# A fifth early unit, another order of the first steps, and the recurrence's products split between VectorE and GpSimd

## The chip, the cores and the metric

The kernel runs on one core of a Trainium2 chip. It is one program: SyncE's queue issues all DMAs, TensorE (PE) multiplies, VectorE (DVE), ScalarE (ACT) and GpSimd (POOL) do the rest, and the engines meet at semaphores. The metric is the time of the device for one execution, in microseconds (us).

## The reference

The input is x of 8 x 256 x 512 (batch, time, features), a context of the same shape and a mask. For each of the 8 batches two layers are computed, all in float32.

The first layer is a recurrent one. x is normalised and mixed with its row before it; from this come, through five mixes ("spreads" V, K, W, R, G) and five projections, the values v, the keys k, the decays w (two small matrices, dw1 and dw2, and two exponentials), the receptance r and the gate g. For each of 32 heads a state S of 16 x 16 runs through time, with u a fixed factor:

    out_t[d] = sum over k of r_t[k] * (u[k] * k_t[k] * v_t[d] + S[k, d])
    S[k, d]  = k_t[k] * v_t[d] + w_t[k] * S[k, d]

The part with u is called the bonus. The output is normalised by head, gated and projected, x is added, and a feed-forward part (xk, xr, relu squared, sigmoid) follows. The second layer is attention: its queries are the first layer's output, its keys and values come from the context (8 key-value heads of 16, each for 4 query heads), with softmax, an output projection and a last normalisation.

## The kernel before

Time lies along the free dimension and 128 features along the partitions. The states of a batch are cut into **16 units** (`UNITS`): unit u holds the states of chunk c = u % 4 of the features for the four value columns of quarter q = u // 4. A unit passes through one of four buffers AB (`NAB`), 128 x 4 x 256: SyncE loads v, repeated over the partitions, from DRAM scratch (`unit_in`, L210, 512 KB; it waits until `red` of the unit four before); an engine multiplies by k (`product`, GpSimd, L466); VectorE runs four scans (`recurrence`, L845) and multiplies by r (`times_r`, L859); TensorE sums over k (`reduce`, L1217). ScalarE puts the state before time 0 into column 0 (`initial`, L605). `collect` (L870) adds four reduced units to att_fm. `bonus_in` and `bonus_out` (L877, L883) and TensorE's `bonus` (L1206) make the bonus.

Attention of a batch is cut into 16 rounds j (2 query tiles x 8 key-value heads) of four heads. TensorE writes scores (`scores`, L1231), VectorE adds the mask and finds each row's maximum (`largest`, L888, four instructions of L906), ScalarE takes exp (`exps`, L620), TensorE transposes (L1258), ScalarE copies (`turned`, L639), TensorE sums over four rounds (`sums`, L1268). Every fourth round the sums are turned and divided (L919 and L920).

The order of work is written by hand. The whole is a software pipeline of batches with three letters: a the batch before, n the next, m the one after. For each batch b there are two stages:

- **The loop.** The steps i = 0 to 11 hold the units K0 + i = 4 to 15 of batch b. `TICKS[i]` names the attention rounds of batch a in a step, `PIECES[i]` the spreads (sp..) and projections (p.., dw1, dw2) and gates (gta, gtb) of batch n.
- **The tail.** The head norm, output projection and feed-forward of b; the norm and first mix of m; and, in between, the units 0 to 3 of batch n.

Each engine takes its own instructions strictly in order. So a wait in one of them holds all that comes behind it on that engine. GpSimd makes all 128 products, two units ahead (`ahead`, L476), and adds xn to each spread (`piece`, L464), the powers of the norms (`rsqrt`, L453), and the bias (`bias_in`, L486). ScalarE's step begins with `next_initial` (L651), which waits for the load of a unit; the rounds' exps and the copies of the projections stand behind it. TensorE's step is: first round, reduce of the unit before, pieces, (in step 0) the bonus, other rounds. After the last batch (b = 7), attention for it runs alone.

SyncE's list is in one order too: L336 to L419. In the tail it issues the loads of the next batch's units 3, 4, 5 and 6 (`following`, L225), then writes the queries out and, as the next loop begins, reads them back in eight pieces (`queries_in`, L321), then x again, a weight and unit 7.

## Time and profile before

| what | value |
|---|---|
| median of 3 runs | 1616.79 us (1613.2 to 1627.9) |
| the profiled execution | 1609.11 us |
| its span | 1607.3 us |
| PE busy | 1245.0 us, 77% |
| DVE busy | 1204.4 us, 75% |
| ACT busy | 582.1 us, 36% |
| POOL busy | 465.0 us, 29% |
| mean granted TensorE clock | 0.901 |
| moved by DMA | 215.98 MB, 134 GB/s |

The busy shares are means over stages with different limits. The span has a start (to about 85 us), the loop of batch 0 without attention, six periods of about 180.5 us (loop and tail of batches 1 to 6), the loop and tail of batch 7, and the attention of the last batch alone (from about 1502 us).

### The profile page before, as it was taken

The page shows a single profiled execution, that of the slowest core. Times are in us where ns is not written, and L with a number is a line of the kernel's source. Part 1 is how long each engine was busy: PE and PEld are TensorE (multiplying, and loading weights), DVE is VectorE, ACT ScalarE, POOL GpSimd, SP SyncE. Part 2 cuts the span into 40 slices and gives each one's busy share as a digit, 9 for nine tenths or more (in the row PEclk, how much of TensorE's full clock was granted, in tenths as well). Part 3 has the DMA queues.
Part 4 walks back from the last instruction along what each step waited for, and adds up shares of the span by engine and source line. Part 5 has one row for each costly group of instructions (what it writes and reads, how often), then busy time and mean ns, then how long its engine had stood idle before and what let it go on. Part 6 is the DMA issues. An engine that isn't in the chain of part 4 may idle for free.

```text
span 1607.3 us, 17733 instructions
## 1 busy us (share of the span) xinstructions
PE 1245.0 (77%) x6144; PEld 812.6 (51%) x6144; DVE 1204.4 (75%) x2409; ACT 582.1 (36%) x1198; POOL 465.0 (29%) x231
## 2 busy tenths in 40 slices
PE   6757479778987789678987789778987786569465
PEld 5535256455565556455565556455565553345242
DVE  4758966689777988789777987789777996695243
ACT  1201122365216531365216531365216531363173
POOL 3333422323233332423233332423233331230000
PEclk9978789899999899899999999899999898589888
DMA  7533566833884376833884376834884377524410
GB/s 278 151 106 91 128 142 148 167 98 101 195 179 137 76 170 173 185 97 102 194 176 139 77 177 167 185 94 104 192 169 150 74 162 183 118 73 101 78 26 14
DMA packets 80953, 215.98 MB, mean 134 GB/s; under 512 B 8544, under 2 KB 47840, under 8 KB 70368
## 3 DMA queue, kind: packets, MB, share of 16 engines
q1 hardware_dynamic: 80864, 214.84, 56.2%
q8 instruction: 49, 0.80, 0.2%
q14 instruction: 40, 0.33, 0.1%
HBM read 194.90 MB, written 19.92 MB: 134 GB/s over the span
## 4 chain that ended last, share of the span: by engine, by line
PE 46%; DVE 21%; issue 15%; DMA 10%; ACT 5%; SPq 2%; POOL 1%; DVEq 0%; POOLq 0%
PE ps L1108 13%; PE ps L1101 12%; DVE AB L855 10%; DMA AB<-v_scratch 9%; PE ps L1258 4%; DVE SM L906 4%; PE ps L1284 3%; DVE AB L867 2%; PE ps L1143 2%; ACT SM L628 2%; PE ps L1227 2%; PE ps L1245 1%; ACT PT L639 1%; PE ps L1113 1%; PE ps L1134 1%
## 5 line engine op out<-in xcount | busy, mean ns | idle before, releaser
L473 POOL TENSOR_TENSOR AB<-AB,kT 128x1020 f32<-128x1020 f32 x128 | 311.1, 2433 | 590.0 <-DVE AB L867 329.3
L855 DVE TENSOR_TENSOR_SCAN AB<-wT,s,AB 128x255 f32<-128x255 f32 x512 | 461.8, 962 | 5.3 <-POOL AB L473 4.1
L1101 PE MATMUL ps<-X,ring 128*128 128x256 f32 x1024 | 256.8, 411 | 25.1 <-POOL X L464 25.1
L906 DVE CUSTOM_DVE_ANT_0 SM<-ps,mask_t 128x256 f32<-128x256 f32 x512 | 185.1, 416 | 119.7 <-PE ps L1245 119.7
L628 ACT ACTIVATE SM<-SM,nmax 128x256 f32<-128x256 f32 x512 | 218.5, 499 | 103.9 <-DVE nmax L906 103.4
L1101 PEld LDWEIGHTS ps<-X,ring 128*128 128x128 f32 x1024 | 208.0, 207 | 76.6 <-POOL X L464 30.6
L1258 PE MATMUL ps<-ident,SM 128*128 128x128 f32 x1024 | 153.3, 299 | 89.3 <-ACT PT L639 71.3
L1258 PEld LDWEIGHTS ps<-ident,SM 128*128 128x128 f32 x1024 | 126.4, 154 | 135.7 <-ACT SM L628 72.5
L1245 PE MATMUL ps<-K,Q 128*128 128x512 f32 x256 | 115.7, 520 | 98.0 <-issue 57.5
L1108 PE MATMUL ps<-ring,SM 128*128 128x512 f32 x384 | 172.7, 600 | 14.8 <-DVE SM L982 13.6
L464 POOL TENSOR_TENSOR X<-X,xnT_t 128x1024 f32<-128x1024 f32 x40 | 95.4, 2384 | 266.7 <-DVE X L816 266.7
L867 DVE TENSOR_TENSOR AB<-AB,rT 128x1024 f32<-128x1024 f32 x128 | 159.1, 1243 | 10.2 <-ACT AB L612 4.4
L1227 PE MATMUL ps<-AB,pick 128*32 128x256 f32 x1024 | 89.0, 424 | 62.0 <-DVE AB L867 31.2
L639 ACT COPY PT<-ps 128x1024 f32<-128x1024 f32 x128 | 127.8, 999 | 21.5 <-PE ps L1258 21.5
L1101 PE MATMUL ps<-SM,ring 128*128 128x256 f32 x512 | 116.1, 386 | 9.4 <-issue 7.7
L1108 PEld LDWEIGHTS ps<-ring,SM 128*128 128x128 f32 x384 | 71.8, 191 | 98.1 <-issue 96.0
L1101 PEld LDWEIGHTS ps<-SM,ring 128*128 128x128 f32 x512 | 98.0, 193 | 29.0 <-issue 15.7
L816 DVE TENSOR_TENSOR X<-ps,sx_t 128x1024 f32<-128x1024 f32 x40 | 48.9, 1222 | 85.1 <-PE ps L1143 85.1
L1245 PEld LDWEIGHTS ps<-K,Q 128*128 128x128 f32 x256 | 48.5, 219 | 123.0 <-DVE nmax L906 61.9
L453 POOL TENSOR_TENSOR rs<-ve,half 128x1 f32<-128x1 f32 (+1 forms) x40 | 32.5, 814 | 262.4 <-DVE ve L1009 134.0
L1227 PEld LDWEIGHTS ps<-AB,pick 128*32 128x32 f32 x1024 | 24.2, 113 | 122.6 <-issue 76.2
L1143 PE MATMUL ps<-th_t,mw 128*128 128x256 f32 x320 | 79.3, 391 | 2.9 <-DVE X L816 1.3
(118 smaller groups left out, 1296.4 us busy)
## 6 DMA issues: line engine op xcount, KB each, us to landing
AB<-v_scratch SPq DMA_DIRECT2D x128, 512.0 KB
Q<-q_scratch SPq DMA_DIRECT2D x64, 256.0 KB, 13.1
x_in_t<-in_x SPq DMA_DIRECT2D x16, 512.0 KB, 15.7
ring<-in_WkT SPq DMA_DIRECT2D x8, 1024.0 KB, 10.7
ring<-in_WrT SPq DMA_DIRECT2D x8, 1024.0 KB, 10.1
ring<-in_WgT SPq DMA_DIRECT2D x8, 1024.0 KB, 7.6
ring<-in_WoT SPq DMA_DIRECT2D x8, 1024.0 KB, 19.2
ring<-in_fWkT SPq DMA_DIRECT2D x8, 1024.0 KB, 5.3
```

The source lines that it names most:

```text
L473: gp.tensor_tensor(ab, ab, kT[b % 2][:, c:c + 1, 0:T - 1].to_broadcast([P, DH, T - 1]), ALU.mult).then_inc(sem["kv"], 1)
L628: ins = sc.activation(SM[:, (j + 1) % 2, h, :], SM[:, (j + 1) % 2, h, :], ACT.Exp, scale=-1.0, bias=nmax[:, j % 2, h:h + 1])
L639: sc.copy(PT[(j - 1) % NPT][:], fm["B"]).then_inc(sem["pt"], 1)
L855: ins = vv.tensor_tensor_scan(state, wT[b % 2][:, c, 0:T - 1], state, s0[:, b % 2, c, q * DH + k:q * DH + k + 1], ALU.mult, ALU.add)
L867: vv.tensor_tensor(state, state, rT[b % 2][:, c:c + 1, :].to_broadcast([P, DH, T]), ALU.mult).then_inc(sem["y"], 1)
L906: ins = vv.tensor_tensor_reduce(out=SM[:, (j + 1) % 2, h, :], in0=sps, in1=mask[:, j // KVH, :], scale=-1.0, scalar=3.0e38, op0=ALU.add, o ...
L1101: ins = mm(out[:, c, :], w[:, k, c * P:(c + 1) * P], x[:, k, :], start=(k == 0), stop=(k == C - 1))
L1108: ins = mm(out[:, i, :], x[:, k, i * P:(i + 1) * P], w[:, k, :], start=(k == 0), stop=(k == C - 1))
L1143: ins = mm(fm["C"][:, c, :], mw2[:, SLOT[s], c * P:(c + 1) * P], th[:, STREAM[s][0], :], start=True, stop=True)
L1227: ins = mm(ps[j * H:(j + 1) * H, 4, 0:T], pick[:, c, 0:H], AB[:, (b * UNITS + u) % NAB, j, :], start=(c == 0), stop=(c == C - 1))
L1245: mm(tm["A"][:, h, :], Q4[:, 2 * kv + h, qt * P:(qt + 1) * P], K4[:, kv, :, :].rearrange("p a t -> p (a t)"), start=True, stop=True).then_ ...
L1258: ins = nc.tensor.transpose(tm["B"][:, t, h * P:(h + 1) * P], SM[:, j % 2, h, t * P:(t + 1) * P], ident[:])
```

## The change

- `K0` is 5: the tail holds the units 0 to 4 of the next batch, the loop has 11 steps with the units 5 to 15. `TICKS` begins in step 3 and goes in twos and threes.
- The products: VectorE makes them, except those of the units 8 to 14 of the batches 1 to 7 (`POOLED`, 49 of 128), which GpSimd makes in the unit's own step, as soon as `times_r` of the unit before is done. VectorE's product of unit u + 1 stands directly behind the scans of unit u.
- In a loop's step VectorE takes two rounds of maxima ahead of the scans (before: one ahead, one behind them).
- In each of the first three steps the spread stands ahead of the projection; the bonus stands between the first spread and pV, its input goes to T2 and not to att_fm, and `bonus_out` is done in step 1. TensorE reduces the units 4 and 5 behind the spread W of step 1.
- In the tail: `times_r(n, 3)`, the scans of unit 4 and the product of unit 5 stand ahead of VectorE's copy into T1; reduce of unit 3 stands ahead of the spread V; `times_r(n, 4)` ahead of the last norm. SyncE issues the load of unit 7 ahead of `queries_out`.
- dw1 is padded with zeros to 128 columns. `centre_state` moves to step 6. The squares of ScalarE and the values written out wait for `scan` where they waited for `kv`.

```diff
-K0 = 4
+K0 = 5
-TICKS = [[], [], [0], [1, 2], [3, 4], [5, 6], [7, 8], [9, 10], [11, 12], [13, 14], [15, 16], [17, 18, 19]]
+TICKS = [[], [], [], [0, 1], [2, 3], [4, 5], [6, 7, 8], [9, 10], [11, 12, 13], [14, 15], [16, 17, 18, 19]]
-PIECES = [["pV", "spK"], ["pK", "spW"], ["dw1", "spR", "dw2"], [], ["pRa"], ["pRb"], [], ["spG"], [], ["pGa"], ["pGb", "gta"], ["gtb"]]
+PIECES = [["spK", "bonus", "pV"], ["spW", "pK"], ["spR", "dw1", "dw2"], ["pRa"], ["pRb"], ["spG"], [], ["pGa"], [], ["pGb"],
+          ["gta", "gtb"]]
+POOLED = [(b, u) for b in range(1, B) for u in range(8, UNITS - 1)]
+OWN = [(b, u) for b in range(B) for u in range(UNITS) if (b, u) not in POOLED]
-        dw1 = sb("dw1", [P, C, DEC])
+        dw1 = sb("dw1", [P, C, P])
...
 SyncE, tail
                 freed("fWvT", b)
+                if n is not None:
+                    following(n, 4)
                 queries_out(b)
...
 GpSimd
-                if u == 0:
-                    pool.wait_ge(sem["proj"], count("proj", b, PROJ["pK"]))
+                if past("y", b, u):
+                    pool.wait_ge(sem["y"], count("y", b, u))
...
             def loop(b, a, n):
                 for i in range(STEPS):
+                    if (b, K0 + i) in POOLED:
+                        product(b, K0 + i)
                     if n is not None:
                         for name in PIECES[i]:
                             piece(n, name)
-                    if past("y", b, K0 + i + 1):
-                        pool.wait_ge(sem["y"], count("y", b, K0 + i + 1))
-                    ahead(b, K0 + i)
                     if i == 8 and a is not None:
                         bias_in(a)
 (all other calls of ahead and product on GpSimd are removed)
...
 ScalarE
-                act.wait_ge(sem["kv"], count("kv", b, UNITS))
+                act.wait_ge(sem["scan"], count("scan", b, UNITS))
...
 tail, at its end
+                if n is not None:
+                    initial(n, 5)
...
 VectorE
+            def product(b, u):
+                c, n = u % C, b * UNITS + u
+                dve.wait_ge(sem[f"vb{n % NAB}_in"], 16 * (n // NAB + 1))
+                if u == 0:
+                    dve.wait_ge(sem["proj"], count("proj", b, PROJ["pK"]))
+                ab = AB[:, n % NAB, :, 1:T]
+                vv.tensor_tensor(ab, ab, kT[b % 2][:, c:c + 1, 0:T - 1].to_broadcast([P, DH, T - 1]),
+                                 ALU.mult).then_inc(sem["kv"], 1)
+            def next_product(b, u):
+                b, u = (b, u + 1) if u + 1 < UNITS else (b + 1, 0)
+                if (b, u) in OWN:
+                    product(b, u)
 recurrence(b, u)
-                dve.wait_ge(sem["kv"], n + 1)
+                if (b, u) in POOLED:
+                    dve.wait_ge(sem["kvp"], POOLED.index((b, u)) + 1)
+                else:
+                    dve.wait_ge(sem["kv"], OWN.index((b, u)) + 1)
...
                 ins.then_inc(sem["scan"], 1)
+                next_product(b, u)
 loop
-                    for j in ticks[0:1]:
+                    if i == 1:
+                        bonus_out(b)
+                        collect(b, 0)
+                    for j in ticks[0:2]:
                         largest(a, j)
-                    if u >= C and u % C == 1:
+                    if u > C + 1 and u % C == 1:
                         collect(b, u // C - 1)
                     recurrence(b, u)
-                    for j in ticks[1:2]:
+                    for j in ticks[2:3]:
                         largest(a, j)
                     times_r(b, u)
-                    if i == 0:
-                        bonus_out(b)
-                    for j in ticks[2:]:
+                    for j in ticks[3:]:
                         largest(a, j)
...
 tail, behind the res of the feed-forward
+                if n is not None:
+                    times_r(n, 3)
+                    recurrence(n, 4)
                 dve.wait_ge(sem["x2T_ps"], count("x2T_ps", b, 1))
                 vv.tensor_copy(T1[:, C // 2:C, :], fm["A"][:, C // 2:C, :]).then_inc(sem["x2T_high"], 1)
                 if m is not None:
                     piece(m, "spV")
                 if n is not None:
-                    times_r(n, 3)
+                    times_r(n, 4)
...
 TensorE, loop
-                    reduce(b, u - 1)
-                    if n is not None:
-                        for name in PIECES[i]:
+                    if i > 1:
+                        reduce(b, u - 1)
+                    for name in PIECES[i]:
+                        if name == "bonus":
+                            bonus(b)
+                        elif n is not None:
                             piece(n, name)
-                    if i == 0:
-                        bonus(b)
+                        if name == "spW":
+                            reduce(b, u - 2)
+                            reduce(b, u - 1)
 TensorE, tail
                 ins.then_inc(sem["x2T_ps"], 1)
+                if n is not None:
+                    reduce(n, 3)
```

## Rows read from the trace of the kernel before

**Rows 1.** The page: groups by line; busy, mean ns, idle before and releaser.
```profile
L473 POOL TENSOR_TENSOR AB<-AB,kT 128x1020 f32<-128x1020 f32 x128 | 311.1, 2433 | 590.0 <-DVE AB L867 329.3
L855 DVE TENSOR_TENSOR_SCAN AB<-wT,s,AB 128x255 f32<-128x255 f32 x512 | 461.8, 962 | 5.3 <-POOL AB L473 4.1
L867 DVE TENSOR_TENSOR AB<-AB,rT 128x1024 f32<-128x1024 f32 x128 | 159.1, 1243 | 10.2 <-ACT AB L612 4.4
...
L464 POOL TENSOR_TENSOR X<-X,xnT_t 128x1024 f32<-128x1024 f32 x40 | 95.4, 2384 | 266.7 <-DVE X L816 266.7
```

**Rows 2.** The page: the chain that ended last, shares of the span by engine.
```profile
PE 46%; DVE 21%; issue 15%; DMA 10%; ACT 5%; SPq 2%; POOL 1%; DVEq 0%; POOLq 0%
```

**Rows 3.** Stage windows: batch 2's tail and batch 3's loop; PE, PEld, DVE, ACT, POOL.
```profile
572.00:633.00 61.00, 58.88 (x250) 36.43 (x249) 50.21 (x85) 17.20 (x35) 17.12 (x10) 1.00 0.71 169
633.00:753.00 120.00, 92.46 (x524) 62.83 (x523) 98.67 (x218) 55.46 (x114) 39.94 (x17) 0.91 0.57 135
636.00:666.00 30.00, 23.25 (x94) 16.07 (x93) 19.96 (x26) 2.12 (x3) 7.02 (x3) 0.83 1.10 204
675.30:750.50 75.20, 59.02 (x384) 38.40 (x383) 66.49 (x171) 46.88 (x95) 26.36 (x12) 0.93 0.33 88
```

**Rows 4.** Timeline of VectorE and GpSimd, loop of batch 3: start, duration, instruction.
```profile
687.25 2.37 POOL L473 TENSOR_TENSOR AB<-AB,kT 128x1020 f32<-128x1020 f32 x1 [6.84 <-DVE AB L867]
688.37 0.42 DVE L906 CUSTOM_DVE_ANT_0 SM<-ps,mask_t 128x256 f32<-128x256 f32 x1
...
700.00 2.66 DVE L855 TENSOR_TENSOR_SCAN AB<-wT,s,AB 128x255 f32<-128x255 f32 x4
...
716.93 2.36 POOL L473 TENSOR_TENSOR AB<-AB,kT 128x1020 f32<-128x1020 f32 x1
717.03 4.72 DVE L855 TENSOR_TENSOR_SCAN AB<-wT,s,AB 128x255 f32<-128x255 f32 x4
```

**Rows 5.** View of the product's line L473: least, median, longest of its durations in ns.
```profile
L473 POOL TENSOR_TENSOR AB<-AB,kT x128: 2332/2357/3323, 45.7 to 1440.2; 128x1020 f32<-128x1020 f32 x128
```

**Rows 6.** The chain in order of time, from the queries to the first rounds.
```profile
644.70 22.41 DMA AB<-v_scratch
...
667.23 1.70 ACT SM L628 x4
...
674.04 1.06 PE ps L1258 x8
```

**Rows 7.** Timeline of GpSimd: the product that waits for unit 8's load.
```profile
674.15 2.38 POOL L473 TENSOR_TENSOR AB<-AB,kT 128x1020 f32<-128x1020 f32 x1 [2.43 <-DMA AB<-v_scratch]
```

**Rows 8.** Timelines of batch 3's tail: VectorE and TensorE around the queries.
```profile
798.21 0.69 DVE L1044 SCALAR_TENSOR_TENSOR res<-rT,res 128x512 f32<-128x512 f32 x1
801.67 0.69 DVE L1047 COPY SM<-ps 128x512 f32<-128x512 f32 x1 [2.76 <-PE ps L1113]
803.20 7.07 PE L1101 MATMUL ps<-SM,ring 128*128 128x256 f32 x32
```

**Rows 9.** Timeline of VectorE, batch 3's loop: the third round's maxima, the last collect.
```profile
675.37 0.42 DVE L906 CUSTOM_DVE_ANT_0 SM<-ps,mask_t 128x256 f32<-128x256 f32 x1 [1.19 <-PE ps L1245]
...
750.12 0.42 DVE L875 TENSOR_TENSOR att_fm<-ps,att_fm 128x256 f32<-128x256 f32 x1
```

**Rows 10.** Timelines of batch 0: GpSimd's wait for unit 3's load, then VectorE.
```profile
78.21 2.34 POOL L473 TENSOR_TENSOR AB<-AB,kT 128x1020 f32<-128x1020 f32 x1 [14.33 <-DMA AB<-v_scratch]
...
113.75 1.23 DVE L885 TENSOR_TENSOR att_fm<-ps,vT 128x1024 f32<-128x1024 f32 x1 [15.37 <-PE ps L1214]
116.35 6.51 DVE L855 TENSOR_TENSOR_SCAN AB<-wT,s,AB 128x255 f32<-128x255 f32 x4
201.18 0.42 DVE L875 TENSOR_TENSOR att_fm<-ps,att_fm 128x256 f32<-128x256 f32 x1 [0.61 <-PE ps L1227]
```

**Rows 11.** Timeline of VectorE, batch 7: its wait for the queries, and its last collect.
```profile
1378.34 0.42 DVE L906 CUSTOM_DVE_ANT_0 SM<-ps,mask_t 128x256 f32<-128x256 f32 x1 [13.99 <-PE ps L1245]
1452.97 0.41 DVE L875 TENSOR_TENSOR att_fm<-ps,att_fm 128x256 f32<-128x256 f32 x1
```

47 lines of the change are left out of this document (17 added, 30 removed).

## The prediction, made before the change was run

> **What bounds the kernel now.** I read the page's groups by line first, then the chain, then the windows by stage, then the timelines of one period (batch 2's tail, batch 3's loop). The groups show where the moved work is: 128 products on GpSimd at 2433 ns, 512 scans at 962 ns, 128 multiplications by r at 1243 ns [rows 1]. The last one has the product's shape, so it is the product's price on VectorE; packed behind others it adds 1.14 us. The chain gives no single bound: TensorE 46%, VectorE 21%, DMA 10% [rows 2]. The windows say where each counts. A tail of 61 us has TensorE busy for 58.9 at full clock: it is TensorE's. A loop of 120 us has VectorE busy for 98.7 and TensorE for 92.5, the clock at 0.91 of full [rows 3]. Inside the loop there are two parts. From 636 to 666 us the DMA engines are full (share 1.10), VectorE only 20 of 30 us [rows 3]: the queries, x, two weights and unit 7 go through at once, and the chain holds 22.4 us of waiting for unit 7's load, behind which ScalarE's first exp stands [rows 6]. From 675.3 to 750.5 DMA is light and VectorE has 66.5 of 75.2 us, TensorE 59.0 [rows 3]: mostly VectorE's.
>
> **The scans' stall.** Four scans take 2.66 us alone, 4.72 when GpSimd's product (2.36) begins 0.1 us earlier [rows 4]; the maxima keep their 0.42 us beside a product [rows 4]. All scans at 2.66 a unit would be 128 x 2.66 = 340 us against 461.8 [rows 1]: 121 us are stall.
>
> **The change part by part.**
>
> *Products moved.* 79 products come to VectorE: 79 x 1.14 = 90 us; 79 x 2.43 = 192 us leave GpSimd. The stall that goes is up to 121 us, less what GpSimd's other work still causes: its spread additions (2.4 us each, five a batch [rows 1]) and the bias. Some lie beside work on PSUM or beside waits; I keep 5 us a batch, so 80 of 121 go. VectorE's total is about unchanged, 10 us more. So it matters where each lies.
>
> *The tail, batches 1 to 6.* VectorE gets five products less one that is still in the loop's time (4 to 5.7 us), a scan group and one times_r (3.8). Cover: it has 50.2 of 61 busy [rows 3]. The products of units 1 and 2 lie at waits or behind slack of about 1 us. Those of units 3 and 4 stand ahead of the mix of m and of the feed-forward's result: 2.3 us. The result ended at 798.9 and TensorE transposes it at 800.6 [rows 8], so 0.6 to 1 us of it shows. Then the scans of unit 4 and the product of unit 5 stand ahead of the copy that the query projection waits for: 801.2 + times_r 1.14 + 2.66 + 1.14 = 806.3, copy 0.7, so TensorE begins at 807.0 and not at 803.2 [rows 8]. I take **+3.6 us** for the queries and all that hangs on them.
>
> *The head of the loop.* Bonus ahead of pV costs TensorE about 3.6 us of waiting and puts pV and pK 6 to 10 us later. They are covered: the next thing is dw2, whose input ScalarE makes behind the load wait. Unit 7 is loaded in the tail, from about 622 us. But ScalarE's exp of round 0 moves one step on, behind the load of unit 9. In the queue the bytes ahead of unit 9 are then those now ahead of unit 8, which landed at 674.1 [rows 7]. With 3.6 us of delay: 677.7. The exp takes 1.7, from the first transposes to the maxima it is 675.37 - 674.04 = 1.33 [rows 6, 9], semaphores and the state's copy some 0.4: round 2's maxima begin at **681.1** where they now begin at 675.4. By then unit 8 is finished, where now unit 7 is.
>
> *The rest of the loop.* From there VectorE has 14 rounds x 1.38 (four maxima, 0.345 from start to start) = 19.3, seven units x 3.8 = 26.6, four quarters of the output 2.4, spread G 1.1, gates 1.2, collects 1.0, centring 0.7, two products 2.3: 54.6 us, against 66.5 now [rows 3]. The differences: one unit less, no product beside the scans (about 7.4 us of stall in this batch), a centring that now stalls. Waits: a pair of maxima with TensorE's scores between them 0.5 x 7 = 3.5; GpSimd's product behind its own addition of spread G 1.3; one projection step 3.5; the last turn 0.7: 9 us, where there are 8.7 now. 681.1 + 63.6 = 744.7 against 750.1 [rows 9]: a gain of 5.4 us. I take back 2.4 for TensorE's half clock, which falls after waits and which I can't place (the clock stood at 0.93 of full here [rows 3]): **-3 us a batch**, six times -18. Ends: -7 (all counted) and +4 (the 3.6 kept, nothing gained).
>
> *Batch 0.* It has no attention. Now unit 5's scans begin at 116.35, 15.4 us having gone into a wait for the bonus, since GpSimd's products of units 4 and 5 wait for loads ahead of pV's spread; from there 11 units take 84.8 us, 7.7 each [rows 10], most of them stalled. After: 2.66 + 1.14 + 1.14 = 4.94 a unit. Against it: VectorE itself now waits for the loads, first unit 3's (to 78.2 us [rows 10], ahead of batch 1's mix, which began at 73.3: with the product about 6 us later). The bonus input I put at 105, pV and pK (9.8 and 9.4 us at the clock of this stage, each behind a spread of 1.9) then end at 118 and 131, and spread R is there at 134; then 8 units x 4.94 + 8 for additions' stalls and gates: 181.6, against 201.2 [rows 10]. Less 3 for what I can't see: **-17**. Ends -25 and -8.
>
> *Batch 7.* VectorE waits 14 us for the queries with units 4 and 5 done; from 1378.3 to 1453.0 it is full [rows 11]. After, units 5 to 7 lie in the wait, two units off the full part: 2 x 3.8, and some 6 us of stalls; against it 3.6 of delay and 3 for the exp behind unit 9: **-7**. Ends -11 and -1.
>
> *At no cost.* The wider dw1 (as many columns streamed); reduce 3 (moved, same count); load of unit 7 ahead of queries_out (its reduce is done before the queries are); squares waiting for the scans (collect 3 comes later anyway); GpSimd's remaining queue (29% busy). The last attention from 1502 us is untouched.
>
> **Sum.** -18 - 17 - 7 = -42. From the profiled 1609.1: 1567. The median of the runs is 7.7 above the profiled time, so 1575; I say **1573**.
>
> **Rivals.**
> - *B: the steady loops gain nothing.* Unit 9's load and the queries' delay take back what the stalls give, or TensorE becomes the bound (59.0 of 75.2 now [rows 3]). Only batches 0 and 7 count: -24, so 1593. For it: 63.6 us with 54.6 busy is a tighter VectorE than any stage now. Chance 0.17.
> - *C: the pooled products come late.* GpSimd starts one only when times_r before it is done; beside VectorE's two-input work it has taken up to 3.3 us [rows 5], and where a step has one round or TensorE's scores are late, the scans stand behind it, 0.5 to 1 us x 49 = 25 to 49. Then 1597 to 1620. For it: the order is product, wait, scan, with no lead. Against: two rounds are 2.76 us, the product 2.36. Chance 0.10.
> - *E: the move cancels out.* VectorE gets 90 us of products and loses 80 us of stall, in places where both count alike: nothing is gained, the time stays at the median, 1617. For it: the two sums are that near, and VectorE bounds most of the loop. Against: in batch 0 alone a unit falls from 5.9 (4.7 + 1.14, three of four units) to 4.94, and a unit of batches 1 to 7 that GpSimd serves pays no product. Chance 0.05. The Trainium skill (Perfetto Trace Analysis, "Optimizing Scalar/DVE Operations") warns of this case: the two engines share an SBUF read port, so moving operations between them might not help. By that rule the time would be E's; the scans' stall [rows 4] bears out the sharing, and the maxima beside a product [rows 4] show work that escapes it.
> - *D: slower, by the tail.* The place is VectorE's queue ahead of the copy for the query projection. If unit 5's load or reduce is late there, the product waits and everything behind it. It decides from about 8 us of delay in place of 3.6: then queries, unit 9, and round 0 are 4.5 more late, pK too, and the loop gives at most 5: +6 a batch, 36, less 20 from batches 0 and 7: 1633. Chance 0.11.
> - A: the forecast, 0.57, own range 1550 to 1592.
>
> **Range and chances.** About 1% can be told from no change here, that is 1600.6 and 1633.0. A lies whole below; of B two thirds, of C a third; E and the rest of both within; D above. Faster 0.57 + 0.12 + 0.03 = 0.72, same 0.17, slower 0.11. The range 1548 to 1610 holds A nearly whole, B, and half of C.
>
> **What would show it.** GpSimd's products 49 x about 2.36, VectorE's 79 x about 1.2; the scans' mean at 720 to 780 ns; VectorE busy about unchanged; the loop of a steady batch from 120 to about 113 us with the tail 61 to 65, the period 177.5; batch 0's last collect near 184; the query projection 3 to 4 us later in the tail; the first exp behind a load. Wrong would be: a period over 180, scans still near 900 ns, or VectorE waiting for GpSimd in most pooled steps.

## The result, and the profile after

The changed kernel takes 1603.02 us (median of 14 runs, 1598.64 to 1613.49) against 1617.22 for the kernel before on the same chips (14 runs): a ratio of 0.992, 95% interval 0.989 to 0.994. The forecast was 1573. The gain is real and a third of what was forecast. By its number it lies between rival B (1593) and the middle of rival C (1597 to 1620); by what the stages show, it is B, in which only the batches at the two ends gain. The profiled execution took 1601.03 us, its span is 1598.9 us, the mean granted clock 0.894 (before 0.901).

The page after: first the busy times by engine, then the chain's shares by engine, then groups by line (busy, mean ns | idle time before and its releaser). They answer to [rows 1, 2].

```profile
PE 1250.0 (78%) x6144; PEld 817.8 (51%) x6144; DVE 1164.8 (73%) x2488; ACT 580.6 (36%) x1198; POOL 270.1 (17%) x152
...
PE 41%; DVE 20%; issue 17%; DMA 14%; ACT 4%; POOL 3%; SPq 0%; POOLq 0%; DVEq 0%
...
L861 DVE TENSOR_TENSOR_SCAN AB<-wT,s,AB 128x255 f32<-128x255 f32 x512 | 364.2, 773 | 12.6 <-POOL AB L479 10.6
L915 DVE CUSTOM_DVE_ANT_0 SM<-ps,mask_t 128x256 f32<-128x256 f32 x512 | 185.4, 420 | 198.2 <-PE ps L1261 198.0
...
L479 POOL TENSOR_TENSOR AB<-AB,kT 128x1020 f32<-128x1020 f32 x49 | 115.5, 2358 | 356.2 <-DVE AB L874 261.4
...
L839 DVE TENSOR_TENSOR AB<-AB,kT 128x1020 f32<-128x1020 f32 x79 | 94.5, 1196 | 12.9 <-DMA AB<-v_scratch 12.9
```

The moved work is priced as forecast: 79 products at 1196 ns on VectorE, 49 at 2358 ns on GpSimd, the scans down from 962 to 773 ns. They give back 98 us of stall, and VectorE is busy 40 us less. The maxima now wait 198 us for TensorE's scores (before 119.7). Of these 78 us more, 59 lie in the heads of the six loops with attention, between the queries and the first exp (69.9 in place of 11.2), and 18 in their rounds (71.2 in place of 52.7).

**Where in the span.** The marks are the low part of the queries on VectorE (the end of a tail) and the head norm's reciprocal (the end of a loop). Span, after minus before, in us:

| stretch | before | after | difference | forecast |
|---|---|---|---|---|
| start and batch 0, to the first queries | 269.1 | 247.8 | -21.3 | -17 |
| six loops with attention (mean) | 122.1 | 120.6 | -8.7 in all | -39.6 |
| five tails with a batch to come (mean) | 59.1 | 61.8 | +13.7 in all | +18 |
| the tail of batch 6 | 54.4 | 62.7 | +8.2 | +3.6 |
| loop and tail of batch 7 | 158.9 | 155.2 | -3.7 | -7 |
| last attention | 97.0 | 100.4 | +3.4 | 0 |

The forecast's -39.6 are its -3 a batch less the 3.6 of the tail, six times. Batch 0 and the tails in sum come out near their terms. The loops don't: 1.45 us each in place of 6.6. The differences add up to -8.4 us, where the medians differ by 14.2: the trace of the kernel before is of an execution 8 us below its median, that of the kernel after of one 2 us below. So a loop's figure from two traces can be off by about 1 us.

Stage windows of the kernel after, columns as in [rows 3]: batch 2's tail, batch 3's loop, and the loop's part from the first exp to the last collect.

```profile
553.29:614.82 61.53, 57.82 (x231) 34.23 (x229) 52.77 (x92) 16.07 (x35) 7.37 (x6) 0.97 0.67 159
614.82:734.46 119.64, 95.52 (x540) 66.91 (x541) 91.12 (x220) 56.26 (x117) 27.87 (x12) 0.89 0.57 139
656.30:730.85 74.55, 60.98 (x383) 39.99 (x380) 61.33 (x176) 49.33 (x102) 18.65 (x8) 0.91 0.34 90
```

In the loop VectorE has 91.1 us of work where it had 98.7 [rows 3], and the loop is hardly shorter: most of what VectorE saved has become waiting. TensorE's work is the same, at a lower granted clock (0.89 against 0.91).

**The head of the loop** in batch 3. Timelines of ScalarE, TensorE and VectorE (start, us, instruction, idle before and releaser); queries' low part at 614.82.

```profile
649.38 0.20 ACT L597 COPY AB<-s 128x4 f32<-128x4 f32 x1 [9.42 <-DMA AB<-v_scratch]
649.48 0.37 ACT L570 ACTIVATE hid_t<-ps 64x256 f32<-64x256 f32 x1
...
649.90 3.71 PE L1204 MATMUL ps<-hid_t,dw 128*128 128x256 f32 x8 [6.78 <-ACT hid_t L570]
653.12 0.96 PE L1261 MATMUL ps<-K,Q 128*128 128x512 f32 x2
653.65 1.57 ACT L576 ACTIVATE wT<-ps,vec 128x256 f32<-128x256 f32 x4 [3.81 <-PE ps L1204]
653.88 0.42 DVE L915 CUSTOM_DVE_ANT_0 SM<-ps,mask_t 128x256 f32<-128x256 f32 x1 [11.22 <-PE ps L1261]
...
656.22 0.18 ACT L597 COPY AB<-s 128x4 f32<-128x4 f32 x1
...
656.30 3.30 ACT L613 ACTIVATE SM<-SM,nmax 128x256 f32<-128x256 f32 x8
...
661.27 0.42 DVE L915 CUSTOM_DVE_ANT_0 SM<-ps,mask_t 128x256 f32<-128x256 f32 x1 [0.63 <-PE ps L1261]
```

ScalarE's copy of unit 8's first state waits for unit 8's load, 34.6 us behind the queries. Everything of step 2 stands behind it on ScalarE: the tanh of dw1, so TensorE's dw2 (6.8 us idle, then 3.71 us at a granted clock of 0.53, where the kernel before took 1.99 at 1.00), so the first scores, the decays, and the first exp at +41.5. Unit 9's load is not waited for: its copy, at 656.22, has no idle time before it. It is the same in the other five loops with attention.

### The profile page after: what moved, and what is told of

It is laid out like the page before. It is cut to its first block, busy times and chain, and to the rows that moved or that the text cites. A ratio compares the mean times of both kernels' runs of the same rounds, so it can differ in the third digit from the quotient of the medians.

```text
span 1598.9 us, 17680 instructions
## 1 busy us (share of the span) xinstructions
PE 1250.0 (78%) x6144; PEld 817.8 (51%) x6144; DVE 1164.8 (73%) x2488; ACT 580.6 (36%) x1198; POOL 270.1 (17%) x152
## 4 chain that ended last, share of the span: by engine, by line
PE 41%; DVE 20%; issue 17%; DMA 14%; ACT 4%; POOL 3%; SPq 0%; POOLq 0%; DVEq 0%
PE ps L1117 12%; PE ps L1124 10%; DMA AB<-v_scratch 10%; DVE AB L861 6%; PE ps L1274 4%; PE ps L1300 3%; DVE SM L915 3%; DMA x_in_t<-in_x 3%; DVE AB L874 2%; PE ps L1243 2%; ACT PT L624 2%; POOL AB L479 2%; PE ps L1261 2%; PE ps L1204 2%; PE ps L1230 1%
## 5 line engine op out<-in xcount | busy, mean ns | idle before, releaser
L861 DVE TENSOR_TENSOR_SCAN AB<-wT,s,AB 128x255 f32<-128x255 f32 x512 | 364.2, 773 | 12.6 <-POOL AB L479 10.6
L915 DVE CUSTOM_DVE_ANT_0 SM<-ps,mask_t 128x256 f32<-128x256 f32 x512 | 185.4, 420 | 198.2 <-PE ps L1261 198.0
L1117 PE MATMUL ps<-X,ring 128*128 128x256 f32 x1024 | 246.2, 399 | 4.7 <-POOL X L470 4.7
L1117 PEld LDWEIGHTS ps<-X,ring 128*128 128x128 f32 x1024 | 202.5, 201 | 51.2 <-issue 16.5
L1274 PE MATMUL ps<-ident,SM 128*128 128x128 f32 x1024 | 148.6, 292 | 68.4 <-ACT PT L624 62.7
L1124 PE MATMUL ps<-ring,SM 128*128 128x512 f32 x384 | 185.5, 637 | 18.4 <-DVE SM L992 17.2
L1274 PEld LDWEIGHTS ps<-ident,SM 128*128 128x128 f32 x1024 | 122.1, 150 | 120.2 <-issue 64.1
L479 POOL TENSOR_TENSOR AB<-AB,kT 128x1020 f32<-128x1020 f32 x49 | 115.5, 2358 | 356.2 <-DVE AB L874 261.4
L1261 PE MATMUL ps<-K,Q 128*128 128x512 f32 x256 | 113.0, 509 | 56.7 <-issue 36.0
L1124 PEld LDWEIGHTS ps<-ring,SM 128*128 128x128 f32 x384 | 76.2, 203 | 110.1 <-issue 108.4
L1243 PE MATMUL ps<-AB,pick 128*32 128x256 f32 x1024 | 84.6, 411 | 60.5 <-DVE AB L874 30.8
L1117 PE MATMUL ps<-SM,ring 128*128 128x256 f32 x512 | 118.5, 391 | 13.1 <-issue 7.7
L839 DVE TENSOR_TENSOR AB<-AB,kT 128x1020 f32<-128x1020 f32 x79 | 94.5, 1196 | 12.9 <-DMA AB<-v_scratch 12.9
## 6 DMA issues: line engine op xcount, KB each, us to landing
Q<-q_scratch SPq DMA_DIRECT2D x64, 256.0 KB, 13.1
```

What stands on the lines that cost most here:

```text
L479: gp.tensor_tensor(ab, ab, kT[b % 2][:, c:c + 1, 0:T - 1].to_broadcast([P, DH, T - 1]), ALU.mult).then_inc(sem["kvp"], 1)
L861: ins = vv.tensor_tensor_scan(state, wT[b % 2][:, c, 0:T - 1], state, s0[:, b % 2, c, q * DH + k:q * DH + k + 1], ALU.mult, ALU.add)
L915: ins = vv.tensor_tensor_reduce(out=SM[:, (j + 1) % 2, h, :], in0=sps, in1=mask[:, j // KVH, :], scale=-1.0, scalar=3.0e38, op0=ALU.add, o ...
L1117: ins = mm(out[:, c, :], w[:, k, c * P:(c + 1) * P], x[:, k, :], start=(k == 0), stop=(k == C - 1))
L1124: ins = mm(out[:, i, :], x[:, k, i * P:(i + 1) * P], w[:, k, :], start=(k == 0), stop=(k == C - 1))
L1243: ins = mm(ps[j * H:(j + 1) * H, 4, 0:T], pick[:, c, 0:H], AB[:, (b * UNITS + u) % NAB, j, :], start=(c == 0), stop=(c == C - 1))
```

## The experiments

Each kernel is the kernel after with the edit shown, unless it says otherwise. The columns: q0 is the first queries' low part; exp the mean time from a queries' low part to the first exp, rounds from there to the last collect (both over six loops); tail the mean of five, tail 6 that of batch 6. The ratio is to the kernel before on the same chip. The stage columns are of one profiled execution each. The two traces of the same kernel, late_copies and late_again, differ by 2.6 us in q0 and by 0.3 to 0.5 in the means, and the first exp, with nothing changed ahead of it, comes at 41.4 to 43.6 us in after, half_scans and half_proj. Where stages and times disagree, the times decide.

| kernel | us | ratio, 95% | q0 | exp | rounds | tail | tail 6 |
|---|---|---|---|---|---|---|---|
| before | 1617.2 | | 269.1 | 35.3 | 82.9 | 59.1 | 54.4 |
| after | 1603.0 | 0.989 to 0.994 | 247.8 | 41.4 | 75.2 | 61.8 | 62.7 |
| b0_vector (of before) | 1607.0 | 0.991 to 0.996 | 262.8 | 35.0 | 84.3 | 59.1 | 54.4 |
| old_order | 1606.1 | 0.991 to 0.997 | 251.5 | 43.2 | 74.2 | 61.6 | 62.8 |
| hid_first | 1597.1 | 0.983 to 0.989 | 247.7 | 43.0 | 73.7 | 61.6 | 62.8 |
| copy_first | 1599.0 | 0.985 to 0.991 | 249.6 | 42.2 | 75.5 | 62.4 | 56.4 |
| one_ahead | 1590.5 | 0.980 to 0.986 | 245.8 | 42.9 | 72.9 | 61.7 | 61.0 |
| half_scans | 1576.1 | 0.972 to 0.979 | 245.1 | 42.2 | 71.5 | 61.8 | 62.9 |
| half_proj | 1573.7 | 0.971 to 0.979 | 247.2 | 43.6 | 68.8 | 62.0 | 62.6 |
| all_vector | 1596.2 | 0.983 to 0.990 | 245.5 | 42.5 | 74.2 | 61.8 | 65.2 |
| centre_2 | 1584.2 | 0.976 to 0.984 | 249.7 | 43.7 | 71.5 | 61.7 | 62.6 |
| late_alone | 1576.0 | 0.969 to 0.976 | 249.0 | 37.0 | 76.3 | 61.8 | 62.8 |
| late_copies | 1549.9 | 0.957 to 0.965 | 247.6 | 35.5 | 72.5 | 61.9 | 62.8 |
| late_again | 1551.1 | 0.956 to 0.962 | 250.2 | 35.8 | 73.0 | 61.6 | 62.9 |
| late_tail | 1570.2 | 0.960 to 0.975 | 251.5 | 35.2 | 73.8 | 65.4 | 58.3 |
| combo2 | 1584.5 | 0.978 to 0.984 | 248.8 | 36.1 | 78.4 | 61.9 | 61.4 |
| late_vector | 1622.5 | 1.003 to 1.006 | 250.0 | 41.9 | 77.3 | 61.8 | 62.0 |
| before_late (of before) | 1617.8 | 0.997 to 1.004 | 270.5 | 28.8 | 91.8 | 59.1 | 54.4 |

### Batch 0: the products or the order

**b0_vector**, the kernel before with batch 0's products on VectorE, each behind the scans of the unit before:

```diff
+                if b == 0 and u + 1 < UNITS:
+                    product(b, u + 1)
```

> The kernel before, with one part of the change alone: VectorE makes the 16 products of batch 0, GpSimd those of the other batches, order and K0 as before. Theory (batch 0 gave all of the gain): in the traces the changed kernel's batch 0 ends 21.3 us earlier (q_lo of batch 0 at 247.8 against 269.1); this kernel should take 12 to 22 us of that, the periods of batches 1 to 6 staying at 180.5 to 182, the whole 1597 to 1605. Rival (batch 0's gain needs the fifth early unit and the new piece order): under 8 us gained.

Batch 0 became 6.3 us shorter of the 21.3: the rival's side (under 8). The products alone are less than a third; the theory's 12 to 22 was a miss.

**old_order**, the first three steps in the order before:

```diff
-PIECES = [["spK", "bonus", "pV"], ["spW", "pK"], ["spR", "dw1", "dw2"], ...
+PIECES = [["pV", "spK", "bonus"], ["pK", "spW"], ["dw1", "spR", "dw2"], ...
```

> The kernel after, with the first three steps in the old order: projection V ahead of spread K, with the bonus behind the spread; projection K ahead of spread W; dw1 ahead of spread R. Only TensorE's, VectorE's and ScalarE's order within these steps changes. Theory: the new order of these steps is what gave batch 0 the 15 us that VectorE's products (b0_vector) did not give there, since no engine waits for the bonus behind the projection; undone, batch 0's last output is 8 to 15 us later and the steady periods are the same or 1 us better (dw1 no longer behind spread R), so 1605 to 1617. Rival: batch 0's gain comes from the fifth early unit alone; then batch 0 keeps its 21 us and the time is within 4 us of the kernel after's 1603.

Batch 0 lost 3.7 us, less than the theory's 8 to 15; the time, 3 us above the kernel after, lies in the ranges of both. The 3.7 is hardly above what single traces differ by: batch 0, unchanged, takes 245.1 to 247.8 us in half_scans, half_proj, all_vector and the kernel after. What is left of the 21.3, 11.3 us, must go with the fifth early unit and what moved with it; this rest was not isolated.

### What holds the first exp

**hid_first**, step 2's pieces ahead of the next unit's state copy on ScalarE:

```diff
+                    if n is not None and i == 2:
+                        for name in PIECES[i]:
+                            piece(n, name)
                     next_initial(b, u)
```

> The changed kernel, but in step 2 ScalarE does its pieces (the tanh of dw1, the two exponentials of dw2) ahead of the state's copy that waits for unit 8's load. Theory (the first exp is held by unit 8's load, then tanh, dw2 on TensorE and the two exponentials, one behind the other, 6.9 us, and not by unit 9's load, as the prediction said): the first exp comes 4 to 6.5 us earlier than 41.5 us behind q_lo, the loop of batches 1 to 6 gets 3 to 6 us shorter, the whole 18 to 36 us less than the changed kernel. Rival 1 (unit 9's load binds next): the exp moves under 2 us. Rival 2 (the exp is earlier but VectorE or TensorE bind the rest): exp 5 us earlier, loop under 2 us shorter.

The time fell by 6 us and not by the theory's 18 to 36, and not through the exp, which came no earlier: rival 1. ScalarE's timeline of this kernel (queries at 610.48):

```profile
645.90 0.20 ACT L597 COPY AB<-s 128x4 f32<-128x4 f32 x1 [1.56 <-DMA AB<-v_scratch]
654.25 0.20 ACT L597 COPY AB<-s 128x4 f32<-128x4 f32 x1 [8.14 <-DMA AB<-v_scratch]
654.35 2.10 ACT L613 ACTIVATE SM<-SM,nmax 128x256 f32<-128x256 f32 x5
```

With the decay's chain out of the way the next copy waits for unit 9, 43.8 us behind the queries. Two holds end within 2.5 us of each other; taking away one shows the other. (In the kernel after, unit 9's load had landed by +41.4. Here SyncE issues the load behind it at +34.1 and not at +41.7, so it runs beside unit 9's; that this is why unit 9's lands later was not tested.) Both holds hang on one thing, the copies' place ahead of the exps.

**late_copies** takes both away: `next_initial` at the end of ScalarE's step, and `centre_state` in step 2.

```diff
-                    next_initial(b, u)
 ...(ScalarE's pieces and rounds of the step)
+                    next_initial(b, u)
-                    if n is not None and i == 6:
+                    if n is not None and i == 2:
                         centre_state(n)
```

> The changed kernel, but ScalarE puts the next unit's state in place at the end of each step, not at its beginning, so that neither the tanh of dw1 nor the exps of rounds 0 and 1 stand behind the load of unit 9; and the centring of the state stands in step 2, beside no product of GpSimd. Theory (two chains end at the first exp: unit 8's load with dw1's and dw2's functions behind it at 41.5 us behind q_lo, and unit 9's load at 43.9, which is why moving the functions alone did not bring the first exp forward): first exp at 34 to 37 us behind q_lo, loop 4 to 7 us shorter, the whole 25 to 45 us less than the changed kernel. Rival (VectorE's product and scans of unit 9, which need the same load, take its place): first exp early, loop under 2 us shorter, whole within 12 us.

1549.9 us, 53 below the kernel after and 64 below the kernel before on its chip: it beats both, and by more than the theory's 25 to 45. **late_again** is the same kernel on another chip:

> late_copies once more, unchanged, on one chip with centre_2 and all_vector, since late_tail (1570, with one run of 1552) and late_alone (1576) ran on another chip and are to be compared with it. Theory: 1545 to 1560 again, ratio to the kernel before 0.958 to 0.966, so the edit of centre_state is worth 20 us or more on top of the late copies. Rival: this kernel varies with the chip or the run, and the median lies nearer to late_alone's, 1562 to 1575.

1551.1 us: it stands. **late_alone** has only the copies moved, **centre_2** only `centre_state`:

> The kernel after, with one edit: ScalarE's next_initial (the copy of the next unit's first state, which waits for that unit's load) stands at the end of its step and not at the head. centre_state stays in step 6. It splits the two edits of late_copies (1549.9 us). Theory: the copy's place ahead of the pieces and exps is all of the loss, since it alone held dw1, dw2 and the first exp behind unit 8's and unit 9's loads; then the first exp comes 35.5 us behind the queries' low part as in late_copies and the time is 1546 to 1556. Rival: centre_state in step 2, which took the 2.3 us instruction off the busy rounds, carries a good part (2.3 us a batch and the stall in one round, 16 us in all): then 1562 to 1572.

> The kernel after with one edit: centre_state in step 2 and not in step 6. Its fourth instruction's partner, a VectorE operation on 128x4 elements, takes 2.35 us in step 6, beside GpSimd's work, and the scores of that step are then waited for 4.4 us. With late_copies and late_alone it gives all four combinations of the two edits. Theory: the two edits act on different stretches and add up: late_copies without this edit was 26 us slower, so this edit alone gives 20 to 28 us, 1575 to 1583. Rival: it only pays where the first exps come early; while they wait for a load the head of the loop takes back what the rounds gain, and the time is 1594 to 1604.

The copies alone give 27 us (mostly 4.4 us a loop at the first exp), `centre_state` alone 19 (3.1 us a loop by the time; its rounds are 3.7 shorter, the first exp 2.2 later), both together 53. late_alone's theory, that the copies are all of it, fell, and its time is 4 us above the rival's range too; centre_2's, that the two about add up, holds (46 against 53; its own time was 1 us outside the range given). Why one short instruction is worth that much the timelines say, first of the kernel after, then of all_vector (no product on GpSimd), one_ahead and centre_2:

```profile
689.62 2.34 POOL L479 TENSOR_TENSOR AB<-AB,kT 128x1020 f32<-128x1020 f32 x1 [5.34 <-DVE AB L874]
...
689.64 2.35 DVE L828 TENSOR_SCALAR mean<-mean 128x4 f32<-128x4 f32 x1
...
703.66 0.42 DVE L915 CUSTOM_DVE_ANT_0 SM<-ps,mask_t 128x256 f32<-128x256 f32 x1 [4.42 <-PE ps L1261]
```

```profile
688.53 0.17 DVE L828 TENSOR_SCALAR mean<-mean 128x4 f32<-128x4 f32 x1
```

```profile
681.03 2.36 POOL L479 TENSOR_TENSOR AB<-AB,kT 128x1020 f32<-128x1020 f32 x1 [5.97 <-DVE AB L874]
682.42 0.99 DVE L828 TENSOR_SCALAR mean<-mean 128x4 f32<-128x4 f32 x1
```

```profile
641.99 2.16 POOL L470 TENSOR_TENSOR X<-X,xnT_t 128x1024 f32<-128x1024 f32 x1 [7.67 <-DVE X L803]
642.07 2.11 DVE L828 TENSOR_SCALAR mean<-mean 128x4 f32<-128x4 f32 x1
```

Four elements a partition take 2.35 us when GpSimd's product begins 0.02 us before, 0.99 when it begins 1.39 us before, and 0.17 with nothing of GpSimd beside them. A round's maxima stand behind it, then the scores, transposes and sums that hang on them. centre_2 and late_copies don't take the stall away: in step 2 the line still takes 2.11 us, beside GpSimd's addition to spread R. They take it to a place where no round stands behind it.

**before_late** makes the same move of the copies in the kernel before.

> The kernel before (products on GpSimd, four early units), with ScalarE's next_initial at the end of each step. Theory: in that kernel the first exp stood 35.3 us behind the queries' low part, behind the queries' own way through the DMA queue or behind unit 7's load at nearly the same time, so moving the copy gives 0 to 1.5 us a batch, 1608 to 1617: the copy's place only hurts in the changed kernel, where one more unit stands in front. Rival: the loads' waits hold the exps in the kernel before as well (22 us of the chain waited for unit 7's load), and the gain is 4 us a batch or more, 1590 or less; then late_copies' gain has little to do with the change under study.

No change (0.997 to 1.004), as the theory's time said, though not by its mechanism: the first exp came 6.5 us earlier (28.8 against 35.3), and the rounds took 8.9 us longer. In the kernel before, an earlier exp only waited further on; that VectorE's queue is what it waited for fits its 72.8 us of work in 82.9 us of rounds, but was not tested there. So the copies' place became a cost through the change under study.

### What sets the rounds

**half_proj**, the four projections of r and g sum two of four chunks for batches 2 to 7 (half of their sum is left out), and **half_scans**, the scans of the pooled units run over 127 of 255 columns (the rest is left out):

```diff
-                    for k in range(C):
+                    for k in range(K):          # K = 2 for pRa, pRb, pGa, pGb of n >= 2
```

```diff
-                    state = AB[:, n % NAB, k, 1:T]
+                    end = T // 2 if (b, u) in POOLED else T
+                    state = AB[:, n % NAB, k, 1:end]
```

> The changed kernel, but the projections of r and g for batches 2 to 7 add up two of their four chunks (half of these products is left out): 1.8 us less of TensorE in each of four steps, 7.3 us a batch, in the loops of batches 1 to 6. Theory (the rounds' chain through TensorE holds the loop): the stretch from first exp to last collect falls by 4 to 7 us a batch, the whole 24 to 42 us less than the changed kernel. Rival (VectorE's work sets it): under 2 us a batch, under 12 us in all.

> The changed kernel, but the scans of the units 8 to 14 of batches 1 to 7 run over the first 127 columns only (the recurrence of these units is left out from there on): about 1.3 us less of VectorE a unit, 9 us a batch. Theory now (from the first exp to the last collect the loop is held by the chain of the attention rounds through TensorE, ScalarE and VectorE, in which the projections stand; attention alone needs some 60 us after the last batch): the 75 us fall by 1 to 4 us, VectorE's waits for scores grow by 5 to 8 us a batch, the whole 10 to 25 us less than the changed kernel. Rival (the prediction's reading: VectorE's work sets this stretch): it falls by 7 to 9 us a batch, the whole 50 to 60 us less.

half_proj takes 7.3 us from TensorE in each loop (at full clock) and the rounds shrink by 6.4, but the first exp comes 2.2 us later; by the time, 29.3 us over six loops, it is 4.9 us a loop. half_scans takes 7.5 us from VectorE in each loop (its scans fall from 364.2 to 311.4 us in all) and the rounds shrink by 3.7. The whole falls by 27.0 us, above the theory's 10 to 25 and half of the rival's 50 to 60. Of this batch 7 gives 7.9 alone: its loop falls from 102.2 to 94.3 us, VectorE's work in it by 7.6. There, with no projections in the loop, VectorE's time counts in full. The six loops are left with 19 us, 3.2 of 7.5 each.

**all_vector**: `POOLED = []`, no product on GpSimd.

> The kernel after with no product on GpSimd: VectorE makes all 128. It puts 49 x 1.14 = 56 us on VectorE, 8 us a batch, and takes away the waits for GpSimd's product (10.6 us in the whole kernel) and what GpSimd's products stall. Theory: the rounds' stretch waits for TensorE and not for VectorE (198 us of waits for scores), so most of the 8 us a batch lies in those waits: 1603 to 1625. Rival: VectorE's time counts in full, as my sum had it: 7 x 8 less 10 to 15, so 1644 to 1650.

VectorE gets the products, 8 us a loop, and the kernel is 7 us faster, below even the theory's 1603 to 1625; the rounds are 1.0 us shorter. Two things of GpSimd's go with it: the stall of `centre_state` (2.2 us) and the waits for its products (1.2 us a loop). In the rounds of the six loops VectorE's work grows by 4.8 us in the mean (61.1 to 65.9), and its waits for scores shrink by 4.1 (11.9 to 7.8). How much of this is the centring's place and how much is products lying in waits was not separated. The three together, for the six loops: a microsecond of TensorE's projections counts for 0.7 (by the time) to 0.9 (in the rounds), one of VectorE's scans for 0.4 to 0.5. Neither engine sets the rounds alone, and VectorE's time does not count in full, as the prediction had it.

### What the pairs and GpSimd's product are worth

**one_ahead**, one round's maxima ahead of the scans and one behind, as before:

```diff
-                    for j in ticks[0:2]:
+                    for j in ticks[0:1]:
```

> The changed kernel, but with the maxima placed as before: one round ahead of the scans, one between scans and times_r. Theory (the pair covers GpSimd's product): the scans of the pooled units wait 1 to 1.5 us each for the product, 49 x 1.2 = 40 to 60 us more wait, the whole 15 to 50 us slower than the changed kernel. Rival (the pair costs as much as it covers, since VectorE waits for TensorE's scores between and ahead of the two: 198 us of such waits against 120 before): waits for scores fall by as much as the waits for products grow, the whole within 8 us.

12.5 us faster than the kernel after, where the theory had 15 to 50 slower and the rival no change. The waits for scores fall from 198.0 to 177.3 us and those for GpSimd's products grow from 10.6 to 27.4, so in waits the rival's exchange is there. But the edit also moved the centring against GpSimd's product, and its line takes 0.99 us in place of 2.35 in each of the six loops. That is 8 us of VectorE's time in the middle of the rounds, and this alone may be the gain; that the pairs cost anything here is not shown. **combo2** is one_ahead on top of late_copies:

> late_copies and, with it, the maxima placed as before the change (one round ahead of the scans, one behind them). If the two gains are separate (12.5 us of the placement, 25 to 45 us of the copies), 1548 to 1565; if both take the same wait, no better than the better of the two alone.

Now, with the centring out of the rounds in both kernels, the same edit costs 34.6 us, and the 1548 to 1565 of two separate gains are missed. VectorE's timeline (queries at 611.15):

```profile
648.80 2.67 DVE L861 TENSOR_TENSOR_SCAN AB<-wT,s,AB 128x255 f32<-128x255 f32 x4 [5.89 <-POOL AB L479]
```

and in the whole kernel the scans wait 72.6 us for GpSimd's products, against 41.2 in late_copies and 10.6 after. Here the pair covers a good part of GpSimd's product.

**late_vector** is late_copies with `POOLED = []`.

> late_copies (1549.9 and 1551.1 us) with no product on GpSimd, as in all_vector: VectorE makes all 128. In late_copies the scans wait 41 us for GpSimd's products, and VectorE would get 49 x 1.14 = 56 us. Theory: with the copies late as without, the rounds' stretch is bound by TensorE's chain of rounds and projections, so the 56 us lie mostly in waits for scores (119 us) and the 41 us go: 1538 to 1556. Rival: with the head of the loop repaired VectorE is near its limit (60 of 73 us busy in the stretch), 8 us a batch count against 6 of waits for GpSimd and the queue's room is used up: 1560 to 1580.

1622.5 us, 72.6 above late_copies and outside both expectations. The same edit had given 7 us in all_vector. VectorE's timeline, queries at 619.02:

```profile
654.70 1.22 DVE L839 TENSOR_TENSOR AB<-AB,kT 128x1020 f32<-128x1020 f32 x1 [14.18 <-DMA AB<-v_scratch]
...
658.35 2.11 DVE L828 TENSOR_SCALAR mean<-mean 128x4 f32<-128x4 f32 x1
...
660.76 0.42 DVE L915 CUSTOM_DVE_ANT_0 SM<-ps,mask_t 128x256 f32<-128x256 f32 x1
```

and GpSimd's product of the same unit in late_copies (queries at 595.00), with ScalarE's first exp:

```profile
630.49 0.20 ACT L597 COPY AB<-s 128x4 f32<-128x4 f32 x1 [2.77 <-DMA AB<-v_scratch]
630.59 1.70 ACT L613 ACTIVATE SM<-SM,nmax 128x256 f32<-128x256 f32 x4
```

```profile
630.53 2.36 POOL L479 TENSOR_TENSOR AB<-AB,kT 128x1020 f32<-128x1020 f32 x1 [6.19 <-DMA AB<-v_scratch]
```

Unit 8's load lands 34.6 to 35.7 us behind the queries in all three of these loops. The question is what stands behind the instruction that waits for it. In the kernel after it is ScalarE's copy, with the decay's chain behind, and by it the first scores. In late_vector it is VectorE's product (14.2 us), with the centring (2.11 us, beside GpSimd's addition) and the first maxima behind, at +41.7. In late_copies ScalarE's copy waits as well and the first exp starts right behind it, at +35.6, but decays, scores and maxima are done by then, and GpSimd's product holds up no other engine's round. The later head is 6.4 of the 11.2 us that a loop of late_vector loses. The other 4.8 lie in its rounds (77.3 against 72.5), where VectorE has 67.1 us of work in place of 57.6 and 6.6 us less of waits. Why the products lay in waits in all_vector and only partly do here was not followed up.

### The tail

**copy_first**, the scans of unit 4 behind the copy for the query projection:

```diff
-                    recurrence(n, 4)
                 dve.wait_ge(sem["x2T_ps"], count("x2T_ps", b, 1))
 ...(the copy, spV of m)
+                    recurrence(n, 4)
```

> The changed kernel, but in the tail VectorE's copy for the query projection and spread V's product stand ahead of the scans of unit 4 and the product of unit 5. Theory (these 3.8 us ahead of the copy are the tail's +2.8 us and are the delay of the queries): the tail of batches 1 to 6 falls from 61.5-62.7 to 59-60 us, and the loop stays, so the whole is 12 to 18 us less than the changed kernel. Rival (the tail's delay is hidden by the loop's own wait for the loads, which then grows): tail shorter, loop longer by as much, whole within 4 us.

The five tails stay (62.4), that of batch 6 falls from 62.7 to 56.4, and the whole is 4 us less. So the copy is what delays the projection by more than 0.5 us only in batch 6. There TensorE waits for it and, after the wait, takes 9.71 us for the 32 matmuls that took 7.14 before. TensorE's timeline of the kernel after, at that place:

```profile
1330.89 9.71 PE L1117 MATMUL ps<-SM,ring 128*128 128x256 f32 x32 [3.75 <-DVE SM L1060]
```

In the other five TensorE has work of m in that place, and it waits at most 0.4 us for the copy (in three of them). In batch 3's tail the copy ends at 785.5, the projection starts at 786.15 and the mix of m ends just before it. VectorE and TensorE of batch 3's tail, which answer to [rows 8]:

```profile
784.83 0.68 DVE L1060 COPY SM<-ps 128x512 f32<-128x512 f32 x1
```

```profile
778.96 1.97 PE L1150 MATMUL ps<-X,mw 128*96 128x256 f32 x8
...
784.32 1.99 PE L1159 MATMUL ps<-th_t,mw 128*128 128x256 f32 x8
786.15 7.07 PE L1117 MATMUL ps<-SM,ring 128*128 128x256 f32 x32
```

There the projection starts 51.7 us into the tail (before 49.25). The delay came with the first mix of m (1.7 us late, behind VectorE's units 3 and 4) and reduce of unit 3 (0.6 us) on TensorE. **late_tail** puts both back, on top of late_copies:

```diff
-                if n is not None:
-                    times_r(n, 3)
-                    recurrence(n, 4)
 ...(the mix of m; the copy for the projection)
+                if n is not None:
+                    recurrence(n, 3)
 ...(spV of m)
+                    times_r(n, 3)
+                    recurrence(n, 4)
 and on TensorE reduce(n, 3) behind the query projection
```

> late_copies with the tail's order changed too: on VectorE the scans of unit 3 stand behind the feed-forward's result and the copy of its first half, the mix of m and the copy for the query projection ahead of times_r of unit 3 and the scans of unit 4; on TensorE reduce of unit 3 stands behind the query projection. It takes back what the fifth early unit put ahead of TensorE's chain in the tail: 1.7 us at the mix of m and 0.6 us at reduce. Theory: the tail falls from 61.9 to 59.5 us a batch, and since the queries, and with them everything in the next loop, hang on it, the time falls by 10 to 15 us against late_copies (1549.9), to 1535 to 1541. Rival: the units come later by what the tail saves, the head of the loop has unit 4's scans in its way, and the first rounds wait for them: within 4 us of late_copies.

Neither held: 1570.2, 20 us slower. The projection started 1.1 us earlier, but the queries' low part came at +65.4, behind VectorE's units and its last norm, where the unit's scans also stalled:

```profile
595.93 4.58 DVE L861 TENSOR_TENSOR_SCAN AB<-wT,s,AB 128x255 f32<-128x255 f32 x4
...
605.33 1.21 DVE L1068 TENSOR_TENSOR rT<-wT,kT 128x1024 fp32r<-128x1024 f32 x1
```

In this order VectorE has no room for five early units in the tail; only batch 6's (58.3 against 62.8) gained.

## Why the prediction was wrong

**The failed step is "The rest of the loop".** It took the stretch behind round 2's maxima as VectorE's, 54.6 us of work and 9 of waits, and gave back 2.4 for the clock: 66.0. It took 69.8 in the mean of the six loops (75.2 from the first exp, less the 5.4 from there to round 2's maxima), 69.2 in batch 3. By the terms: VectorE's work was 56.7, the 2.1 more being the centring; waits, with what the clock makes of them, were 13.1 in place of 11.4. With the 2.0 us by which the step from the exp to round 2 was too short, that is about the miss of a loop. Against the kernel before, the rest became 5 us shorter and the head, from the queries to round 2's maxima, 3.3 longer: this is the outcome of rival B (the head takes back what the stalls give), to which the prediction gave 0.17. Its two causes are shown by taking them away: the place of the copies (27 us) and that of the centring (19 us), together 53, more than the 30 by which the time missed the forecast.

That VectorE's time counts in full in the rounds was the premise under it, and it does not hold for the scans (half_scans 3.2 to 3.7 of 7.5 us a loop). Much of what it saves becomes waits for scores, in a chain that goes through TensorE's projections as well (half_proj 4.9 to 6.4 of 7.3). The windows spoke for that: TensorE had 59.0 of 75.2 us of work. A rough size of that chain could have been had from the kernel before. In its last attention, with no recurrence beside it, the 16 rounds go from ScalarE's first exp to TensorE's last turn; and a loop's rounds have four projections and seven reduces between them on TensorE. Timelines of the kernel before, ScalarE and TensorE:

```profile
1534.54 3.37 ACT L628 ACTIVATE SM<-SM,nmax 128x256 f32<-128x256 f32 x8 [24.28 <-DVE nmax L906]
```

```profile
683.15 3.72 PE L1101 MATMUL ps<-X,ring 128*128 128x256 f32 x16
...
1338.39 0.64 PE L1227 MATMUL ps<-AB,pick 128*32 128x256 f32 x8
...
1587.30 0.66 PE L1265 MATMUL ps<-ident,OT 128*128 128x128 f32 x4 [0.78 <-ACT OT L645]
```

1588.0 - 1534.5 = 53.4 us of rounds, 4 x 3.72 = 14.9, 7 x 0.64 = 4.5: 72.8 us, if all of TensorE's other work adds up, against 75.2 measured and 69.4 (3.4 and 66.0) forecast. It is an estimate and no floor: with all of TensorE's work in place the rounds took 71.5 us in centre_2 and in half_scans.

**The centring** was named as one "that now stalls", in the kernel before (2.29 us), and stood in the sum at 0.7 us, as if step 6 had nothing of GpSimd's beside it. GpSimd's product of unit 12 starts there: the three instructions took 2.8 us (689.40 to 692.19), in the middle of the rounds. Moved out of them it gives 3.1 us a loop by the time (centre_2), of the 5.1 that the loops missed.

**The head of the loop**: the first exp was put 41.6 us behind the queries and came at 41.4, for another reason than the one given. It was unit 8's load and the decay's chain behind the same copy, and not unit 9's load, which would have given 43 (hid_first). From the exp to round 2's maxima 3.4 us were forecast and 5.4 measured (5.0 in batch 3): the two rounds' exps go as one pair (3.30 us). The price of this head was in the sum, but as a fact to live with; that the order of one queue makes it, and that it is worth 27 us, was not seen.

**The tails**: 21.6 us forecast, 21.9 measured, by another way. The sum is right by luck: the copy was named as the cause (its start at 806.3 is 806.1 by its own terms), and that is so only in batch 6 (+8.2). In the other five (+2.7 each) it is TensorE's own order and the mix of m.

**Batch 0**: -17 forecast, -21.3 measured. The step put most of it on the products and their stall; those are 6.3, the order at most 3.7, the rest, not isolated, is left to the fifth unit. **Batch 7**: -7 against -3.7; there the first exp does wait for unit 9's load (ScalarE's copy at 1377.44, 2.83 us idle), and scans wait 3.16 us for GpSimd. **The last attention**, untouched, took 3.4 us more in the profiled run; in the traces of all kernels here it takes 93.7 to 101.0 us, so this is no effect of the change.

**The stall and the prices** were right: 98 us of 121 gone (80 forecast), VectorE 40 us less busy (forecast 10 more; the stalls of other operations went too). **Rival E** is not borne out: VectorE's total did not stay, and with all_vector against the kernel after, and late_vector against late_copies, the same move between the two engines gives -7 and +73 us, so it is the place in the queues that decides and not the sum of busy times. The Trainium skill (Perfetto Trace Analysis, "Optimizing Scalar/DVE Operations") warns only that such a move might not help; here it did either, by what stood behind the waiting instruction. **Rival C**, GpSimd's products late, was small in this kernel (10.6 us). With the head mended the scans wait 41.2 us for them (47.9 in late_alone). **Rival D** needed 8 us of delay in the steady tails; five had 2.7, and only that of batch 6 had 8.2.

## What to carry to other kernels

When a stage is said to belong to an engine, ask how long it would be if that engine's work in it were free, and look at how busy the next engine is: with VectorE at 66.5 and TensorE at 59.0 of 75.2 us, a microsecond less of VectorE's scans was worth under half a microsecond. Of a late load ask not only when it lands but which queue stands at it, and what else is in that queue: moving a copy behind the exps was worth 27 us, and with the copies late it cost 73 to have VectorE make the 49 products, of which the first waits for that load. For a short instruction that the other engine can hold up, ask what stands behind it: the centring takes over 2 us in either place, and moving it was worth 19. An edit has no price of its own: one round's maxima fewer ahead of the scans gave 12.5 us in one kernel, where it also shortened the centring's stall, and cost 34.6 in the next.

## What the runs showed of the hardware that was not expected

GpSimd's product of 2.36 us holds a VectorE operation by its start and not by its size: 128x4 elements took 0.17 us alone (all_vector), 2.35 us when the product began 0.02 us ahead and 0.99 when it began 1.39 us ahead, each time to the product's end; the maxima, which read PSUM, kept their 0.42 us. The Trainium skill (SBUF — State Buffer, "Summary: rules for kernel authors") has it that the second to issue is fully blocked where VectorE is in a 2-port mode, or reads two SBUF inputs while GpSimd's operation reads SBUF; the trace agrees with the blocking. The blocked line reads one SBUF input here, and in which mode it ran the trace does not show.

TensorE's granted clock was 1.00 of full (2.4 GHz) over batch 6's query projection in the kernel before, with 0.88 us of wait ahead of it, and 0.73 in the kernel after, with 3.75 us ahead: the full level for a part of it and half of it (1.2 GHz) for the rest, 2.57 us more for 32 matmuls. A late copy costs its lateness and this too.
